# Attention with a mixture of experts: token rows stored as float16 halves, turned by DMA, and one sequence of blocks for each token half

**Trace summary.** The page is one execution under the profiler, slowest core; times in us unless marked ns, Lnnn a source line. Parts: engine busy times, 40 slices in busy tenths (PEclk is TensorE's granted clock), DMA queues, the critical chain, the costliest instruction groups (busy, mean ns, idle before and its releaser), DMA issues. The chain is left out here.

```text
span 1980.9 us, 32951 instructions
## 1 busy us (share of the span) xinstructions
PE 1887.2 (95%) x8986; PEld 913.3 (46%) x8987; DVE 1155.0 (58%) x2978; ACT 725.4 (37%) x1381; POOL 229.4 (12%) x268
## 2 busy tenths in 40 slices
PE   9999999999999999999999999999999996699984
PEld 4454444444444444444444444444444443244541
DVE  2888766655556665555666556555665555244431
ACT  1444353333344433333343333334433343233331
POOL 0000000000000000000000000000000012244432
PEclk9999999999999999999999999999999998999997
DMA  5365565555455555555465555555555586588873
GB/s 170 129 199 181 170 133 127 127 122 122 122 132 127 123 136 122 122 122 127 122 159 140 134 123 120 122 128 129 125 125 133 117 222 182 114 157 159 155 138 59
DMA packets 377105, 271.13 MB, mean 137 GB/s; under 512 B 282739, under 2 KB 282739, under 8 KB 376948
## 3 DMA queue, kind: packets, MB, share of 16 engines
q1 hardware_dynamic: 357556, 227.20, 46.1%
q0 software_dynamic: 16352, 37.30, 10.0%
q10 hardware_dynamic: 3168, 6.29, 1.0%
HBM read 144.28 MB, written 59.33 MB: 103 GB/s over the span
## 5 line engine op out<-in xcount | busy, mean ns | idle before, releaser
L1183 PE MATMUL ps<-key_region,work 128*128 128x512 f16 (+1 forms) x1336 | 513.2, 384 | 56.0 <-DVE work L1135 31.8
L1184 PE MATMUL ps<-key_region,work 128*128 128x512 f16 (+1 forms) x1336 | 511.7, 383 | 0.0
L1185 PE MATMUL ps<-key_region,work 128*128 128x512 f16 (+1 forms) x1336 | 511.4, 383 | 0.0
L662 ACT ACTIVATE work<-work 128x512 f32<-128x512 f32 x256 | 161.2, 630 | 715.0 <-DVE work L887 712.7
L1283 PE MATMUL ps<-val_region,work 128*128 128x512 f16 x1024 | 388.9, 380 | 2.1 <-DVE work L932 2.1
L1285 PE MATMUL ps<-val_region,work 128*128 128x512 f16 x1024 | 388.6, 380 | 0.0
L1284 PE MATMUL ps<-val_region,work 128*128 128x512 f16 x1024 | 388.6, 379 | 0.0
L887 DVE SCALAR_TENSOR_TENSOR work<-ps,r_cur,work 128x512 f32<-128x512 f32 x256 | 192.0, 750 | 219.6 <-PE ps L1185 213.9
L912 DVE TENSOR_TENSOR work<-work 128x512 f16<-128x512 f32 x256 | 176.3, 689 | 113.4 <-ACT work L675 104.6
L1183 PEld LDWEIGHTS ps<-key_region,work 128*128 128x128 f16 x1336 | 133.9, 100 | 228.2 <-issue 88.7
L899 DVE CUSTOM_DVE_ANT_0 work<-work 128x512 f32<-128x512 f32 x256 | 177.2, 692 | 69.4 <-DVE work L893 69.4
(11 more groups left out here) (135 smaller groups left out, 1629.1 us busy)
## 6 DMA issues: line engine op xcount, KB each, us to landing
work<-in_adj SPq DMA_DIRECT2D x256, 256.0 KB, 2.8
work<-slots SPq DMA_DIRECT2D x78, 257.0 KB
work<-in_valueT SPq DMA_DIRECT2D x8, 1024.0 KB, 6.8
work<-in_x SPq DMA_DIRECT2D x8, 1024.0 KB, 5.4
work<-in_keyT SPq DMA_DIRECT2D x8, 1024.0 KB, 5.5
q_scratch<-work SPq DMA_DIRECT2D x8, 1024.0 KB, 5.1
work<-q_scratch SPq DMA_DIRECT2D x32, 256.0 KB, 2.6
work<-in_x SPq DMA_DIRECT2D x32, 256.0 KB, 3.0
```

The source lines that it names most:

```text
L662: nc.scalar.activation(s_abs[:, c % 2, :], s_adj[:, c % 2, :], ACT.Abs).then_inc(abs_done, 1)
L1183: nc.tensor.matmul(bank, st[0], mv[0], start=(k == 0), stop=False)
L1184: nc.tensor.matmul(bank, st[0], mv[1], start=False, stop=False)
L1185: last = nc.tensor.matmul(bank, st[1], mv[0], start=False, stop=(k == n - 1))
```

**Timings so far.**

| what | value |
|---|---|
| median of 3 runs | 1972.73 us (1971.22 to 1975.7) |
| the profiled execution's own time | 1982.69 us |
| its span in the trace | 1980.9 us |
| TensorE busy | 1887.2 us, 95% |
| VectorE busy | 1155.0 us, 58% |
| ScalarE busy | 725.4 us, 37% |
| GpSimd busy | 229.4 us, 12% |
| mean granted clock of TensorE | 0.984 |

**Task.**

```python
# x (4096, 512) f32, adj (4096, 4096) 0/1 f32
def gnn(query, key, value, adj, Wq, bq, Wk, bk, Wv, bv, Wm, bm):
    q = query @ Wq.T + bq
    k = key @ Wk.T + bk
    v = value @ Wv.T + bv
    scores = (q @ k.T) / q.shape[0] ** 0.5
    s = scores * adj
    s = where(abs(s) < 1e-05, -1e9, s)
    return (softmax(s) @ v) @ Wm.T + bm

def ffn(x, Wg, bg, We, be):               # 8 experts of 512 x 512, top 2
    gate = softmax(x @ Wg + bg)
    vals, idx = top_k(gate, 2)
    g = sparse(vals, idx) / sum(vals)
    y = einsum('bsi,eoi->bseo', x, We) + be
    return einsum('bseo,bse->bso', y, g)

x = x + gnn(layernorm(x), key, value, adj, ...)
x = x + ffn(layernorm(x), Wg, bg, We, be)
```

**Change tried.** A row in a slot now holds its high and low float16 halves (1024 elements), the row number, the gate and padding, 528 words in place of 514. Both the gate's input and the blocks of the experts are turned by a DMA transpose, so TensorE does no turns and there is no split after the load. The gate's weights are split to halves too, and the ranks are counted in float16. The blocks run through the first token half and then through the second, with four loads ahead; a scatter-add waits for the three before it only if the table says that an expert (or a padding block) begins with it, and otherwise only for the adds before those. The last tile's rows are scattered after the blocks 10 and 13. The tables get three more steps, and every expert has at least one block. The absolute scores are written to the place of the masked ones, so that their two buffers serve the new row tiles.

```diff
+    SEQ = HALVES * BLOCKS
+    TURN = 8
+    EARLY = 23
+    LATE = 7
+    ROW = D + 16
...
-            def __init__(self, base, j, h, k, alone):
-                self.base, self.j, self.h, self.k, self.alone = base, j, h, k, alone
-                self.b2, self.b4 = base % 2, base % RING
+            def __init__(self, first, turn, h):
+                self.first, self.turn, self.h = first, turn, h
+                self.at = first + turn * TURN if not is0(turn) else first
+                self.b2, self.b4, self.b8 = first % 2, first % RING, first % TURN
             def count(self, back=0):
-                return self.j * RING + (self.base - back + 1)
+                return self.turn * TURN + (self.first - back + 1)
             def uses(self, n, back=0):
-                return self.j * (RING // n) + ((self.base - back) // n + 1)
+                return self.turn * (TURN // n) + ((self.first - back) // n + 1)
+            def added(self, back):
+                return self.uses(RING, back) * 16 + PRIMED
             def has(self, back):
-                return self.base >= back
-        def lead_steps():
-            return [Step(s, 0, 0, s, True) for s in range(LEAD)]
-        def turn_steps(j):
-            return [Step(LEAD + i, j, i % 2, j * 2 + (LEAD if i % 2 == 0 else 0) + i // 2, False)
-                    for i in range(RING)]
-        TURNS = 2 * (BLOCKS - LEAD) // RING
-        def tail_steps():
-            first = LEAD + TURNS * RING
-            return [Step(first + i, 0, 1, BLOCKS - LEAD + i, True) for i in range(LEAD)]
+                return self.first >= back
+        def early_steps():
+            return [Step(s, 0, 0) for s in range(EARLY)]
+        def late_steps():
+            return [Step(BLOCKS + s, 0, 1) for s in range(LATE)]
+        def turn_steps(j, h):
+            return [Step((EARLY, BLOCKS + LATE)[h] + i, j, h) for i in range(TURN)]
+        TURNS = ((BLOCKS - EARLY) // TURN, (BLOCKS - LATE) // TURN)
...
+            def turn_rows(t):
+                sp.wait_ge(row_lo, t + 1)
+                settle()
+                sp.dma_start_transpose(ynT, row_buf[:, 0:2 * D]).then_inc(ynT_loaded, 16)
...
             def load_block(st):
-                if st.has(2):
-                    sp.wait_ge(tokT_mm, st.count(2))
-                    sp.wait_ge(tok_meta, st.count(2))
-                at = sp.value_load(tab_row[0:1, st.h, bass.ds(st.k, 1)], min_val=0, max_val=DUMMY * P)
-                sp.dma_start(tok_in[:, st.b2, :], slots[st.h][bass.ds(at, P), :]).then_inc(tok_loaded[st.b2], 16)
-            lead = lead_steps()
+                if st.has(RING):
+                    sp.wait_ge(y_mm, st.count(RING))
+                if st.has(TURN):
+                    sp.wait_ge(y_added[st.b4], st.added(TURN))
+                at = sp.value_load(tab_row[0:1, bass.ds(st.at, 1)], min_val=0, max_val=DUMMY * P)
+                sp.dma_start_transpose(tokT[st.b4], slots[st.h].bitcast(F16)[bass.ds(at, P), 0:2 * D]).then_inc(tok_loaded[st.b4], 16)
+                with nc.allow_non_contiguous_dma(reason="row number and gate of a token"):
+                    sp.dma_start(tok_meta[:, st.b8, :].bitcast(F32), slots[st.h][bass.ds(at, P), D:D + 2]
+                                 ).then_inc(tok_loaded[st.b4], 16)
...
+            for i, st in enumerate(early_steps()):
+                if i == 4:
                     sp.wait_ge(x1_done, T)
                     sp.dma_start(out_tiles[1][TH - 1], x1_out).then_inc(x1_stored, 16)
-                if i + 2 in PADS_AFTER:
-                    pad_regions(1, PADS_AFTER[i + 2])
+                if i == 6:
+                    turn_rows(T - 1)
+                load_block(st)
+            pad_regions(1)
+            with sp.Fori(0, TURNS[0]) as j:
+                for st in turn_steps(j, 0):
+                    load_block(st)
             sp.wait_ge(padded[1], 16 * E)
-            with sp.Fori(0, TURNS) as j:
-                for st in turn_steps(j):
+            for st in late_steps():
+                load_block(st)
+            with sp.Fori(0, TURNS[1]) as j:
+                for st in turn_steps(j, 1):
...
             def add_block(st):
                 pool.wait_ge(y_scaled, st.count())
-                back = 1 if st.alone else 2
-                if st.has(back):
-                    pool.wait_ge(y_added[(st.base - back) % RING], st.uses(RING, back) * 16)
-                settle()
+                settle()
+                if st.has(1):
+                    first = pool.value_load(tab_first[0:1, bass.ds(st.at, 1)], min_val=0, max_val=16)
+                for back in range(1, RING):
+                    if st.has(back):
+                        pool.wait_ge(y_added[(st.first - back) % RING], first + (st.added(back) - 16))
+                        settle()
                 nc.gpsimd.indirect_dma_start(
-                    out=outs[st.h], out_offset=bass.IndirectOffsetOnAxis(ap=tok_ids[:, st.b4:st.b4 + 1], axis=0),
+                    out=outs[st.h], out_offset=bass.IndirectOffsetOnAxis(ap=tok_id(st.b8), axis=0),
                     in_=y_out[:, st.b4, :], in_offset=None, compute_op=ALU.add).then_inc(y_added[st.b4], 16)
+            for b in range(RING):
+                pool.wait_ge(y_added[b], PRIMED)
+                settle()
+            pool.wait_ge(x1_stored, 16 * TH)
+            pool.wait_ge(tables_done, 1)
+            for i, st in enumerate(early_steps()):
+                add_block(st)
+                if i in (10, 13):
+                    scatter_row(T - 1, 1, int(i == 13))
+            with pool.Fori(0, TURNS[0]) as j:
+                for st in turn_steps(j, 0):
+                    add_block(st)
             pool.wait_ge(x1_stored, 16 * T)
-            for st in lead_steps():
-                if st.k == 3:
-                    scatter_rows(T - 1, 1)
+            pool.wait_ge(tables_done, 2)
+            for st in late_steps():
...
             def absolute(t, c):
                 act.wait_ge(s_read, t * C + c + 1)
-                if not (is0(t) and c < 2):
-                    act.wait_ge(w_done, t * C + c - 1)
-                nc.scalar.activation(s_abs[:, c % 2, :], s_adj[:, c % 2, :], ACT.Abs).then_inc(abs_done, 1)
+                if not is0(t):
+                    act.wait_ge(p_hi, t * C - C + c + 1)
+                nc.scalar.activation(w[:, c * CW:(c + 1) * CW], s_adj[:, c % 2, :], ACT.Abs).then_inc(abs_done, 1)
...
-            def copy_turned(t):
-                act.wait_ge(ynT_mm, t + 1)
+            def split_rows(t):
+                act.wait_ge(yn_done, t + 1)
                 if not is0(t):
-                    act.wait_ge(gate_mm, t)
-                nc.scalar.activation(ynT32, ynT_bank.rearrange("p (k n) -> p k n", k=KC), ACT.Copy).then_inc(ynT_act, 1)
+                    act.wait_ge(slotted, t * 32)
+                nc.scalar.activation(row_hi_part, yn, ACT.Copy).then_inc(row_hi, 1)
...
-            def block_hi(st):
-                act.wait_ge(tokT_mm, st.count())
-                if st.has(2):
-                    act.wait_ge(y_mm, st.count(2))
-                nc.scalar.activation(tokT[:, st.b2, 0], tokT_bank(st.b2).rearrange("p (k n) -> p k n", k=KC),
-                                     ACT.Copy).then_inc(tokT_hi, 1)
             def block_gate(st):
                 act.wait_ge(y_biased, st.count())
+                act.wait_ge(tok_loaded[st.b4], st.uses(RING) * 32)
                 if st.has(RING):
-                    act.wait_ge(y_added[st.b4], st.uses(RING, RING) * 16)
+                    act.wait_ge(y_added[st.b4], st.added(RING))
                 nc.scalar.activation(y_out[:, st.b4, :], y_tmp[:, st.b2, :], ACT.Copy,
-                                     scale=tok_gates[:, st.b4:st.b4 + 1]).then_inc(y_scaled, 1)
-            lead = lead_steps()
-            block_hi(lead[0])
-            for i, st in enumerate(lead):
-                block_hi((lead + turn_steps(0))[i + 1])
+                                     scale=tok_gate(st.b8)).then_inc(y_scaled, 1)
...
-            def route_rows(t, h):
-                if not is0(t):
-                    dve.wait_ge(slotted, t * 32)
-                nc.vector.tensor_copy(row_buf[:, D:D + 1], row_ids[:, bass.ds(t - h * TH, 1)])
+            def route_rows(t):
                 dve.wait_ge(yrstd_done, t + 1)
-                nc.vector.tensor_scalar(row_buf[:, 0:D], x1_out, moments[:, 0, 0:1], rstd[:, 0:1],
+                nc.vector.tensor_scalar(yn, x1_out, moments[:, 0, 0:1], rstd[:, 0:1],
                                         ALU.subtract, ALU.mult).then_inc(yn_done, 1)
+            def route_low(t, h):
+                dve.wait_ge(row_hi, t + 1)
+                nc.vector.tensor_copy(row_id, row_ids[:, bass.ds(t - h * TH, 1)])
+                nc.vector.tensor_tensor(row_lo_part, yn, row_hi_part, ALU.subtract).then_inc(row_lo, 1)
...
-                step(nc.vector.tensor_copy(logits[:, :], gate_bank))
```

(160 more changed lines are left out.)

195 lines of the change are left out of this document (104 added, 91 removed).

**Forecast.** TensorE was taken to bind the attention, and DMA the expert stage after the change. 1973 - 39 (attention) - 3 (expert blocks and waits) - 8 (last tile's scatter) = 1923 us, range 1888 to 1960 us.

**After the run.** New time over old: 0.9694, so faster.

| | before | after |
|---|---|---|
| median | 1974.22 us (1971.22 to 1975.9, 4 runs) | 1913.91 us (1910.78 to 1915.19, 4 runs) |
| ratio | | 0.9694, 95% interval 0.9675 to 0.9713 |
| span of the profiled execution | 1980.9 us | 1911.0 us |
| last chunk of scores scaled, at | 1596.3 us | 1548.8 us |
| first scatter-add of the expert stage, at | 1649.2 us | 1614.3 us |

The last three rows split the 69.9 us between the two spans: the attention gives 47.5 us, the transition to the expert stage (from the last chunk of scores to the first scatter-add) takes 12.6 us back (52.9 us before, 65.5 us after), and the 78 blocks give 34.7 us (323.8 us before, 289.1 us after). The rest is 0.3 us.

A forecast was written before the change was run, and what follows sets the result against it.

The forecast's parts named there:

- The attention: Attention stage, bound by TensorE: turns moved to DMA, gate and ranks in float16 save 1.3 us in each of 30 tiles, 39 us.
- what stays: Attention tile: of near 2 us beside the large matmuls, an estimated 0.7 us is left after the change.
- The expert stage: First to last scatter-add, 324 us before: 321 us forecast for blocks and waits, 3 us less, and some 8 us more saved.
- DMA would bind at 3.6 us a block: Expert stage: adds, turning load and small row-number packets make DMA the limit, about 3.6 us for each of 78 blocks.
- The serial adds at both ends: Ends of the expert stage: 22 serial adds, 5.4 us apart, give way to one chain with about 20 waits.
- The last tile's rows: Expert stage: taking the last tile's scatter out of the early chain of adds saves some 8 us.
- The waits where an expert begins: Expert stage: about 20 waits of 2 us, from 14 changes of expert and some six padding blocks.
- The relief of TensorE among the experts: Expert blocks, 3.3 us each and nearly all TensorE: four turns leave TensorE, 2.6 us left, but then DMA binds.
- The turning loads: Expert blocks: a turning transfer costs about 1.4 us, estimated from the attention stretch, against 0.96 us for the load before.

**Why the prediction was right in its total and wrong in the expert stage.**

The forecast was 1923 us (1888 to 1960) and faster; the kernel takes 1913.9 us, 3.1% less than before. The main cause, 47.5 us of the 69.9 us between the two profiled executions, is float32 work taken off TensorE in the attention, where TensorE has hardly any idle time: with 1.62 us of such work put back in each tile, the kernel took 34 us more. The second, 34.7 us, is the stage of the experts, whose blocks no longer add one by one.

- **The attention: 39 us forecast, 47.5 us in the trace.** The mechanism held: a tile of 128 rows fell from 43.86 to 42.23 us. From start to start TensorE spent 2.00 us of it on four float32 turns, the gate's products and the ranks, and spends 0.27 us now. The mis-sized term is what stays, put at 0.7 us: eight float16 products with 16 columns took 0.21 us together. (The tile of before was read as 43.2 us from a count of records; its instances give 43.86. The forecast saving did not rest on it.) The saving of 1.73 us and the measured 1.63 us agree, for a wait of TensorE for the next queries grew from 3.4 to 7.0 us between 300 and 1500 us, about 0.13 us a tile. With the dead work put back at the same places a tile took 43.49 us (34 us for the kernel, 5 us either way). So a run shows 1.26 of the 1.63 us to be TensorE's time, and the rest is by the sum of starts.
- **The expert stage: 11 us forecast (3 us, and 8 us for the last tile's rows), 34.7 us in the trace.** The step that failed is that DMA would bind at 3.6 us a block, for which packet times had been summed to a share near 1. With the old order of blocks and the turned loads, the alternating blocks took 3.14 us each at a share of 1.11. There 3.4 us of packet time fitted into each 3.14 us, and a load was charged 1.65 us where the changed kernel's trace charges 1.91 us for the same transfer, so the sum of packet times is no price. With the waits where an expert begins left out, 78 blocks took 253.4 us where 78 x 3.6 = 281 us had been forecast: that is 27 of the 32 us by which those blocks and 20 waits of 2 us, 321 us, were put too long. The Trainium skill warns of this: Perfetto Trace Analysis, section Identifying the Most-Contended Engine, says that the 16 engines make DMA occupancy misleading. The runs agree (3.14 us at 1.11, about 3.7 us at 1.01). What holds a block at 3.1 us is not shown.
- **The serial adds at both ends.** That they cost much and that the new order replaces them by fewer waits was right in kind. With the old order and waits restored, the stage took 319.1 us, 30 us more, and the kernel 24 us more (6 us either way); but about 14 of the 30 us are a pause of that run before the first block of the second half, 19.7 us between two adds, so some 16 us are left for order and waits. The two remaining parts of the 34.7 us are estimates from the same traces: 8.6 us for the last tile's rows, and about 10 us for all else that differs between that run and the kernel before (turns moved to DMA, four loads ahead in place of two).
- **The last tile's rows: 8 us forecast.** The pause was read rightly and went away: in the kernel before the scatter kept two adds 14.6 us apart where 6 us was usual; now each of the two scatters fits between adds 4.6 us apart. But the 8 us was taken off a stage of 78 x 3.6 + 20 x 2 = 321 us, which held no such pause, so it was counted twice. This slip made up for part of the block price, which was too high.
- **The waits where an expert begins.** Forecast at 20 x 2 us. With adds sent to rows of their own, so that no such wait was needed, the stage took 253.4 us, 35.7 us less, and 3.2 us a block. The 40 us was near, partly by luck: in that run an add was also charged less (1.66 us of all engines, not 1.80) and the granted clock was 0.95, not 0.88, and no run parts these from the waits. The kernel has these waits so that two adds to the same row are never in flight together. DMA: Bandwidth & Descriptors of the Trainium skill, section Rules for kernel authors, gives the reason: an accumulating transfer reads its destination and writes it later, and a write between the two is lost. No run here shows a lost write.
- **The relief of TensorE among the experts** is worth nothing that can be measured: four dead turns in each block changed the time by -2 us, give or take 12. Part of this may be the granted clock, 0.92 with them and 0.88 without.
- **The turning loads** were expected to cost more than plain ones, and do: with the rows loaded as they lie, the stage was 16.6 us shorter and the kernel took 27 us less (7 us either way). Advanced Engine Details and Errata of the Trainium skill, section X-Bar Transpose (TRN2), calls a turning transfer as fast as a regular one. Here the two are not alike: a block's loads are charged 1.91 us of all engines with the turn and 1.00 us without, and the measurement decides.
- **The transition: nothing forecast, 12.6 us lost.** This term was missing. TensorE waits 11.7 us (0.2 us before) for probabilities that the DMA turns, and the last three of these turns were issued 26 us after the last chunk of scores was scaled, where the last four of before were issued 14 us after it. In between, the queue that issues the DMAs stood 4.8 us for the new turn of the finished rows and then sent 2 MB of biases, which share the DMA engines. Which of the two costs how much was read from the trace alone and not tried.

That the total came within 10 us is partly luck: the attention and the expert stage gave 8 and 24 us more than forecast, the transition took 12.6 us back, and the 8 us counted twice covered part of the miss.

**What to carry to other kernels.**

Price the small work on a saturated TensorE from start to start in the timeline, not by the duration of a record, and take away what is narrow and float32 first. Don't read a DMA share of 1 as a limit: look for a stretch with the same transfers that runs faster. Where adds to memory must not meet, order the work so that neighbours are disjoint by nature (one expert's tokens), and wait only where that ends; what is then left is the drain at each such end, here up to 35.7 us over an estimated 20 ends. And where one queue issues all transfers, look at what a new one stands ahead of: here the turns that the last products waited for.

**What the runs showed of the hardware.**

- Eight float16 products of 128 x 128 by 16 columns took 0.21 us together between two large matmuls, while four float32 products with 8 columns took 0.89 us.
- The share of DMA time by packet durations reached 1.11 at 166 GB/s, with blocks of 3.14 us, while 1.01 went with 3.75 us a block: it is not bounded by 1, and no proof of saturation.
- A stage with long pauses of TensorE had a lower granted clock: 0.88 in the expert stage, 0.92 with four dead turns in each block, 0.95 with the waits where an expert begins left out.
- A scatter-add of 128 rows of 2 KB occupies GpSimd for 1.54 us. Where each waited for the one before, the last eleven followed at 5.4 to 6.4 us; four with no wait between them follow at 1.85 us.
